# Graph attention over 4096 nodes on eight cores: y's column totals added by transfers, the second value scale read earlier

**Profiler page.** The page is one execution under the profiler, slowest core; times in us unless marked ns, Lnnn a source line. Parts: engine busy times, 40 slices in busy tenths (PEclk is TensorE's granted clock), DMA queues, the critical chain, the costliest instruction groups (busy, mean ns, idle before and its releaser), DMA issues.

```text
span 67.5 us, 1625 instructions; the slowest of 8 cores (66.9 to 67.5 us)
## 1 busy us (share of the span) xinstructions
PE 57.7 (86%) x552; PEld 39.3 (58%) x552; DVE 55.8 (83%) x135; ACT 53.2 (79%) x137; POOL 47.8 (71%) x65
## 2 busy tenths in 40 slices
PE   0069979979999999999996999999999999999500
PEld 0023434526677777787763776877686667798400
DVE  0067689899998999989998599999989999997650
ACT  5119679997799999998679799499999999973100
POOL 5901966797849449999999999999999998000020
PEclk9999999999999999999999999999999999999996
DMA  0696899999999899999997300000000000000003
GB/s 0 230 244 108 149 193 315 352 394 352 403 374 253 253 309 355 340 333 345 352 318 294 143 0 0 0 10 0 0 0 0 0 0 10 0 0 0 0 22 138
DMA packets 3608, 11.11 MB, mean 165 GB/s; under 512 B 400, under 2 KB 656, under 8 KB 3600
## 3 DMA queue, kind: packets, MB, share of 16 engines
q1 hardware_dynamic: 3600, 11.01, 51.4%
HBM read 10.75 MB, written 0.26 MB: 163 GB/s over the span
## 4 chain that ended last, share of the span: by engine, by line
PE 50%; ACT 21%; DVE 14%; issue 5%; DMA 5%; DVEq 1%
PE sums L668 7%; PE sums L670 7%; PE sums L671 7%; PE scores L686 6%; PE scores L637 6%; ACT squares_y L339 6%; ACT scores L354 6%; PE scores L643 5%; PE scores L640 5%; DMA x_sb<-x 5%; ACT w_hi L365 4%; DVE scores L497 3%; DVE w_lo L504 3%; PE turned L679 3%; PE scores L647 3%
## 5 line engine op out<-in xcount | busy, mean ns | idle before, releaser
L668 PE MATMUL sums<-v,w_hi 128*128 128x129 f16 x128 | 23.4, 220 | 0.3 <-DVE sums L488 0.3
L670 PE MATMUL sums<-v,w_hi 128*128 128x128 f16 x128 | 23.5, 222 | 0.0
L671 PE MATMUL sums<-v,w_lo 128*128 128x129 f16 x128 | 23.4, 218 | 0.0
L504 DVE SCALAR_TENSOR_TENSOR w_lo<-scores,w_hi 128x512 f16<-128x512 f32 x32 | 21.9, 683 | 1.3 <-ACT w_hi L365 0.6
L365 ACT ACTIVATE w_hi<-scores 128x512 f16<-128x512 f32 x32 | 19.1, 598 | 1.4 <-DVE scores L497 1.3
L354 ACT ACTIVATE scores<-scores 128x512 f32<-128x512 f32 x32 | 19.2, 599 | 0.0
L668 PEld LDWEIGHTS sums<-v,w_hi 128*128 128x128 f16 x128 | 12.4, 96 | 3.1 <-issue 0.5
L670 PEld LDWEIGHTS sums<-v,w_hi 128*128 128x128 f16 x128 | 12.4, 97 | 2.7
L637 PE MATMUL scores<-xt_hi,yt_hi 128*128 128x512 f16 x32 | 12.2, 380 | 1.0 <-DVE w_lo L504 0.7
L671 PEld LDWEIGHTS sums<-v,w_lo 128*128 128x128 f16 x128 | 12.7, 99 | 0.0
L257 POOL TENSOR_SCALAR absent<-adj 128x512 bf16<-128x512 f32 x17 | 11.4, 679 | 1.6 <-DMA adj<-adj_t 1.5
(11 more groups left out here) (83 smaller groups left out, 77.9 us busy)
## 6 DMA issues: line engine op xcount, KB each, us to landing
adj<-adj_t SPq DMA_DIRECT2D x15, 512.0 KB, 16.9
y_sb<-y SPq DMA_DIRECT2D x3, 512.0 KB, 10.6
y_sb<-y SPq DMA_DIRECT2D x2, 256.0 KB, 4.5
adj<-adj_t SPq DMA_DIRECT2D x2, 256.0 KB, 9.3
x_sb<-x SPq DMA_DIRECT2D x1, 256.0 KB, 3.1
out<-result SPq DMA_DIRECT2D x2, 128.0 KB, 1.8
```

The source lines that it names most:

```text
L504: dve.scalar_tensor_tensor(w_lo[:, t % W_SLOTS, :], weights_of(t), PSCALE, w_hi[:, t % W_SLOTS, :], ALU.mult, ALU.subtract).then_inc(lo_re ...
L668: pe.matmul(bank[:, o:o + ACC_W], hi, high, start=(t == 0 and j % PER_BANK == 0), stop=False, skip_group_check=True)
L670: pe.matmul(bank[:, o:o + D], hi, low, start=False, stop=False, skip_group_check=True)
L671: return pe.matmul(bank[:, o:o + ACC_W], lo, high, start=False, stop=(t == MT - 1), skip_group_check=True)
```

**Old kernel.**

| what | before |
|---|---|
| three runs | 69.38, 69.44, 69.54 us; median 69.44 |
| profiled execution, time | 69.23 us |
| its span on the profiled core, the slowest | 67.5 us (the eight cores: 66.9 to 67.5) |
| TensorE matmul busy | 57.7 us (86%) |
| VectorE busy | 55.8 us (83%) |
| ScalarE busy | 53.2 us (79%) |
| GpSimd busy | 47.8 us (71%) |
| the six floors of y's squares on VectorE (L449): shortest, median, longest | 0.16, 0.17, 1.21 us |
| of GpSimd: 8 folds, 17 absences, 8 unit rows, 7 powers of scales | 10.1, 11.4, 8.0, 8.6 us |

**Computes.**

```python
def reference(x, adj, y):                       # x, y: 4096x128, adj: 4096x4096 of 0 and 1, all float32
    h = jnp.maximum(_layernorm(x), 0.0)
    cos = _l2norm(h) @ _l2norm(y).T
    masked = cos + (1.0 - adj) * -1e10
    p = jax.nn.softmax(masked, axis=-1)
    return x + 0.5 * (p @ y) + 0.5 * h
```

**Change tried.** The eight folds on GpSimd and the clearing of `y_fold` are gone. `y_fold` grows from 4 to 16 tiles. SP, behind its last load, issues a transfer inside SBUF that copies tiles 0 to 15 of y into it; GpSimd issues a transfer that adds tiles 16 to 31 onto those, then one that adds the upper 8 tiles onto the lower 8, then one that adds the upper 4 onto the lower 4, each behind the semaphore of the one before. The additions from 4 tiles down to 1 stay on GpSimd, behind the last of them. In GpSimd's program, `absences(18)` and `scale(1)` come ahead of `y_scales(6)` and `to_unit(6)`.

```diff
--- before.py
+++ after.py
@@ -116,7 +116,7 @@
         y_rscale = sb("y_rscale", [P, 2])
         scale_ratio = sb("scale_ratio", [P, 1])
         out_scale = sb("out_scale", [P, 1])
-        y_fold = sb("y_fold", [P, BATCH, D])
+        y_fold = sb("y_fold", [P, MT // 2, D])
         y_total = sb("y_total", [P, ACC_W])
 
         w_hi = sb("w_hi", [P, W_SLOTS, ROWS], f16)
@@ -158,6 +158,7 @@
         v_hi_done, v_ready = sem("v_hi_done"), sem("v_ready")
         ratio_done, summed_early, rescaled = sem("ratio_done"), sem("summed_early"), sem("rescaled")
         folded, total_done = sem("folded"), sem("total_done")
+        fold_copied, fold_added = sem("fold_copied"), sem("fold_added")
         total_spread, tiny_row_done = sem("total_spread"), sem("tiny_row_done")
         summed_late, tiny_added = sem("summed_late"), sem("tiny_added")
         scores_ready, exp_ready, masked = sem("scores_ready"), sem("exp_ready"), sem("masked")
@@ -207,6 +208,9 @@
             load_y(4)
             for k in range(6, MT // ADJ_STEPS):
                 load_adj(k)
+            for i in range(4):
+                sp.wait_ge(y_landed[i], 16)
+            sp.dma_start(y_fold[:], y_sb[:, 0:MT // 2, :]).then_inc(fold_copied, 16)
             sp.wait_ge(finished, 2)
             sp.dma_start(out[:, 2:4, :], result[:, 2:4, :]).then_inc(stored[1], 16)
             sp.wait_ge(finished, 3)
@@ -227,7 +231,6 @@
             pool.memset(ymax_diag[:, P:P + 1], Y_FLOOR / P).then_inc(consts_ready, 1)
             pool.memset(v[:, :, D:D + 1], 1.0).then_inc(consts_ready, 1)
             pool.memset(tiny[:], TINY).then_inc(consts_ready, 1)
-            pool.memset(y_fold[:], 0.0).then_inc(folded, 1)
             pool.memset(y_total[:, D:ACC_W], float(M // P)).then_inc(consts_ready, 1)
 
             def y_scales(group):
@@ -247,9 +250,17 @@
                                    unit_scale_y[:, t0:t1].unsqueeze(2).to_broadcast([P, t1 - t0, D]),
                                    ALU.mult).then_inc(y_unit_done, 1)
 
-            def fold(b):
-                pool.wait_ge(folded, b + 1)
-                pool.tensor_tensor(y_fold[:], y_fold[:], batch(y_sb, b), ALU.add).then_inc(folded, 1)
+            def fold_second_half():
+
+                pool.wait_ge(fold_copied, 16)
+                pool.wait_ge(y_landed[4], 16)
+                pool.dma_start(y_fold[:], y_sb[:, MT // 2:MT, :], accum_op=ALU.add).then_inc(fold_added, 16)
+
+            def fold_dma(half, done):
+
+                pool.wait_ge(fold_added, 16 * done)
+                pool.dma_start(y_fold[:, 0:half, :], y_fold[:, half:2 * half, :],
+                               accum_op=ALU.add).then_inc(fold_added, 16)
 
             def absences(t):
                 i = WALL_TILES.index(t)
@@ -287,33 +298,29 @@
             to_unit(5)
             absences(14)
             absences(15)
-            fold(0)
             absences(17)
-            fold(1)
+            absences(18)
+            scale(1)
             y_scales(6)
             to_unit(6)
-            absences(18)
-            scale(1)
             absences(20)
-            fold(2)
+            fold_second_half()
             to_unit(7)
             absences(22)
-            fold(3)
-            fold(4)
             absences(24)
-            fold(5)
+            fold_dma(8, 1)
             absences(26)
-            fold(6)
-            fold(7)
+            fold_dma(4, 2)
             absences(28)
             pool.wait_ge(var_done, 1)
             pool.tensor_tensor(half_rstd[:], var4[:], neg_half[:, 0:NT], ALU.pow).then_inc(half_rstd_done, 1)
             absences(30)
-
-            half, folds = BATCH, BATCHES + 1
+            pool.wait_ge(fold_added, 48)
+            half, folds = BATCH, 0
             while half > 1:
                 half //= 2
-                pool.wait_ge(folded, folds)
+                if folds > 0:
+                    pool.wait_ge(folded, folds)
                 pool.tensor_tensor(y_fold[:, 0:half, :], y_fold[:, 0:half, :], y_fold[:, half:2 * half, :],
                                    ALU.add).then_inc(folded, 1)
                 folds += 1
```

**After the run.** Change in run time: +5.4%.

| | before | after |
|---|---|---|
| device time, median of 4 runs | 69.49 us (69.38 to 69.79) | 73.29 us (72.83 to 73.91) |
| ratio after to before | | 1.0545 (95% interval 1.0461 to 1.063) |
| span of the profiled, slowest core | 67.5 us | 71.0 us |
| GpSimd busy | 47.8 us | 39.6 us |
| TensorE matmul busy | 57.7 us | 57.7 us |

The change costs 3.8 us, more than the prediction's 1.3 and above its range. GpSimd's work fell by 8.2 us, TensorE's stayed the same, and the time grew: it went into waiting. The page after, of core 2, the slowest there (the page before is of core 1): busy times, transfer rate by slice (here 1.775 us each), chain of waits, and the new transfers (KB, us from issue to landing).

The account below looks back on a forecast made before the run. The prediction took TensorE to bound the kernel from 36.03 us on. It summed 69.4 minus 0.7 regained plus 2.4 for tile 28's late absence to about 71.1, shaded to 70.7 us, range 68.7 to 72.3.

Parts of the forecast that it names:

- TensorE bounds the kernel from 36 us on: Score tiles 22 and 28 take their wall matmul at 44.98 and 54.07 us without idle; any GpSimd wait reaches the end.
- the transfers held GpSimd for longer than TensorE could spare: Four chained transfers hold GpSimd between them; third adding transfer issued at 55.9 us, tile 28's absence 2.4 us late.
- removing the folds wins something ahead of 36 us: Eight folds, 10.1 us of GpSimd, go; VectorE's floor waits at most 0.6 us, so up to 0.7 us comes back.
- The sum, "69.4 minus 0.7 plus 2.4": Whole kernel: 69.4 us, minus 0.7 regained before 36 us, plus 2.4 for tile 28's late absence, about 71.1 us.
- the lateness of tile 28's absence: On GpSimd behind the third adding transfer's issue: absence done at 56.5 us, 2.4 us after TensorE wants it.
- The landing of the copy: Behind the adj loads, draining near 38 us: 1 MB at about 400 GB/s, 2.6 us, landing near 41.5 us.
- upper prices: Adding transfers on GpSimd: bytes counted twice plus 1.8 us landing, 7.0 us for 1 MB, 4.4 for half.
- The shading from 71.1 to 70.7: Final total lowered from about 71.1 to 70.7 us because the second price of an adding transfer is an upper one.
- The upper end of the range, 72.3: Slow end of the forecast device time, 72.3 us; slower than before was given 0.59.
- A wait was worked out for tile 28 alone: TensorE waits 2.4 us for tile 28's absence; absence 30 and the total fit behind that delay.

**Why the prediction was right in its direction and wrong in its size.**

The main cause of the 3.8 us: GpSimd runs its program in order, and the waits for the transfers stood ahead of the absences of tiles 22, 26 and 28, which TensorE needs on time. The last of these was done at 57.5 us on the slowest core, where TensorE had used it at 54.07 before; from then on everything ran about 3.6 us late. It is shown from three sides. With the same transfers, but no absence, total or residual held back by a wait for them (the total cut to four tiles), the kernel took 0.9916 of the time before, just as with no transfers at all. With all absences moved ahead and everything else kept, it took 1.0268 of it, in place of 1.0545. With only the first of the three holds removed (a hold is a stretch in which GpSimd waits, and all that is behind it too) it still took 1.0505.

What the prediction had right: that TensorE bounds the kernel from 36 us on, and that a wait for GpSimd there reaches the end; and that the transfers held GpSimd for longer than TensorE could spare.

What it had right in part, and there by luck: that removing the folds wins something ahead of 36 us, 0.58 us with no transfers, where it forecast up to 0.7. It took this from one row of the profiled core, VectorE's floor of eight squares, 1.21 us long beside the first fold. On six of the eight cores the floor took only 0.62 or 0.63 us, and 0.55 without folds. On these six, more came from a row that it did not name, VectorE's low part of the values v: on all eight cores 1.13 or 1.14 us beside the second fold, 0.73 or 0.74 without folds.

What failed:

- The sum, "69.4 minus 0.7 plus 2.4": the time before, less what is won ahead of 36 us, plus the lateness of tile 28's absence. That lateness was worked out from absolute times, a copy behind the loads and then three transfers in a chain; none of that moves when TensorE is early. The 0.7 us won before only makes TensorE wait longer at that point, so it could not be subtracted. Without it the prediction's own figures give 69.4 + 2.4 = 71.8 us. With only the first hold removed, TensorE began tile 17 1.03 us later than in the change, on the core that is slowest there, and still took the total at 63.98 us, where it was 64.19: the end went with the transfers, not with TensorE.
- The landing of the copy. It was put at 41.5 us, from loads that drain near 38 us and 1 MB at 400 GB/s, 2.6 us. That adds up to 40.6 us, or to 42.4 with the 1.8 us of landing that the other transfers were given, and not to 41.5. On the slowest core GpSimd got past it at 43.06, 1.56 us later than 41.5 (40.8 to 43.1 on the eight cores). The waits for the adding transfers came near their upper prices: 8.10 us from the first issue to the next (8.0 reckoned), 4.82 for the second (5.4 reckoned). 1.56 + 0.10 - 0.58 = 1.08 us: tile 28's absence was done at 57.5 us and not at 56.5. With that, 69.4 + 3.5 is 72.9, against 73.29 measured.
- The shading from 71.1 to 70.7, on the ground that the price of an adding transfer was an upper one. The waits were close to that price, so the shading widened the miss. The upper end of the range, 72.3, has no sum behind it.
- A wait was worked out for tile 28 alone, where TensorE on the slowest core waited for three tiles, 4.56 us in all. That did no harm, since the holds did not add: with the first removed, the time stayed within its interval.

The price of an adding transfer is a place where no row of before helped. By the Trainium skill, "DMA: Bandwidth & Descriptors", section "Anatomy of one DMA — SWDGE (gpsimd) path", a transfer that GpSimd issues takes about 2.0 us plus its bytes at 436 GB/s; as an estimate that is 4.4 us for 1 MB. The trace doesn't agree for a transfer that adds: 7.8 us from issue to landing for 1 MB and 4.5 for half of it.

VectorE's floor was not slow by itself. On two cores of the kernel before, the first fold and the floor ended at 31.98 and 32.01 us, and at 32.39 and 32.43, the floor 0.63 and 1.21 us long: it ends right behind the fold. The Trainium skill, "SBUF — State Buffer", section "Who interferes with whom", tells of one port pair of GpSimd and VectorE which the first to issue holds for its whole instruction, and of VectorE's `tensor_scalar` as an operation that can need it. The trace agrees.

**What to carry to other kernels.**

An instruction that waits on an in-order engine delays all that is behind it: before work is moved off such an engine to transfers, put what others need on time ahead of the wait, and check that the chain of transfers still ends before its result is wanted. The one order tried here with all absences first did not save the change: TensorE then waited 1.8 us for the total. When a delay is worked out from absolute times, time won earlier on the waiting engine can't be subtracted from it, and several such waits in a row didn't add here; the last one set the end. And look at a disputed row on every core before it is priced: 1.21 us for one instruction was two cores of eight, and most of the gain lay in another row.

**What the runs showed of the hardware that was not expected.**

- The adding transfers inside SBUF moved at about half the loads' rate (161 to 221 GB/s by slice for the first, the loads up to 424), and GpSimd was occupied 0.86 to 1.07 us by each issue. With the same half megabyte, the second adding transfer took 4.8 to 4.9 us, from its issue to the next, on the cores of the change, 4.9 to 5.2 with the absences moved ahead, and 5.5 to 7.2 in the two runs where neither an absence nor the total stood behind the transfers. Why is open.
- VectorE's v, a row of 128x512, took 1.13 or 1.14 us beside GpSimd's fold, on all eight cores of the kernel before, and 0.73 or 0.74 where no fold ran.
- TensorE's granted clock stayed at 1.00 in the change on its slowest core, with idle stretches of 2.01, 0.79 and 1.76 us. With the absences first it fell to 0.50 behind 1.81 us of idle on one core, where the stretch from the total to the end took 8.1 us in place of 6.9, and stayed at 1.00 behind 1.44 to 1.92 us on the other seven. With only the first hold removed it fell to 0.50 on one core, behind 2.30 us. What decides is open.
